# Second attention of a two-layer kernel: half-head scores over three PSUM banks, a second work bank, chunks written out

## Chip, cores and metric

The kernel runs on 1 core of one Trainium2 chip. The metric is the device time of the whole kernel in microseconds (us). Five queues run side by side and meet at semaphores: TensorE (PE), VectorE (DVE), ScalarE (ACT), GpSimd (POOL) and SyncE (SP), which only starts transfers here. Each takes its instructions strictly in the order in which they were written.

## What is computed

Two layers, each a cross-attention followed by a mixture of experts, all with a residual and a layer norm ahead. `x` is (4, 512, 128), the context (4, 154, 96). The part that matters here is the second layer's attention, 16 heads of width 8:

```python
q = (x @ Wq + bq).reshape(B, N, 16, 8)          # N = 512 tokens
k = (y @ Wk + bk).reshape(B, M, 16, 8)          # M = 154 context rows
v = (y @ Wv + bv).reshape(B, M, 16, 8)
p = softmax(q . k / sqrt(8))                    # per head, over M
o = p . v                                       # back to (B, N, 128)
x = x + relu(o @ W1 + b1) @ W2 + b2             # its end, an MLP
```

After it come a layer norm, a gate that gives each token 8 logits, and the second mixture of experts.

## The kernel before

The work of this attention goes in four chunks, one for each of the 4 batches of 512 tokens. A chunk has 16 heads in 4 groups of 4, so there are 64 head steps. On every queue `body(b, post, nxt)` writes one chunk; `chunks` writes chunk 0 and chunk 3 out and runs chunks 1 and 2 in a loop over a register (L444 to L449).

**One head.** TensorE makes the scores of 512 tokens in four products of 128 tokens by 154 columns (`score`, L1876). Two of the four are half a head and fill one PSUM bank of 512 columns: `scores` has two pairs of banks, 0 and 1 for even heads, 2 and 3 for odd ones. VectorE takes the negative maximum of each half (`scan`, L1741). ScalarE computes the exponentials with their sums, four instructions for a head (L1666). VectorE forms the reciprocal of the sums (`recip`, L1748), POOL multiplies (`norm_head`, L1536). One group later TensorE turns the normalised probabilities, four transposes into one of two turn banks (`turn_head`, L1896), VectorE copies the turn out (`turn_out`, L1752), and the last columns of a group's four heads make a fifth turn at the group's end. Two groups later TensorE multiplies the turns by the values (`mix`, L1906, bank 6).

**TensorE's order in a head step** (`body`, L1926): all scores of the next head; at a group's first step the mix of two groups ago; the turn of the head one group back; at a group's last step the fifth turn; then the step's events. The scores of half a head wait until the exponentials of the half four places back are done, whose bank they take:

```python
pe.wait_ge(probs1_ready, 32 * b + (8 * g + 2 * i + t // 2 - 3))
```

At a chunk's last step no scores are made; the next chunk's `body` begins with those of its first head.

**Events** (`layer1_slots`, L137) are single pieces of work placed in the head steps: Q0 to Q3 (a query product of three matmuls; ScalarE evacuates it, then VectorE makes the second half of its partitions from the same bank), K0 and K1 (keys of the next chunk), V and VR (values: the first 128 context rows, and the rest), and of the chunk before W1a, W1b and W2 (the MLP), XN (its layer norm turned), LT and LTT (logits). All go through one PSUM bank, `work1` (bank 7): each event's product waits until the event before it has been emptied (`work1_free`, L1840). ScalarE empties an event after the first half of the next head's exponentials (L1671 to L1674), VectorE at the end of its next step (L1777).

**VectorE's order in a step** (L1767 to L1786): scan of both halves, reciprocal of the head before, copy of the turn of the step before, events of the step before. The copies and events of a chunk's last step follow directly behind it, ahead of the next chunk's first scan.

After the chunks, the ends of chunk 3's events run inside the second mixture (`attention_end`, L2094 to L2100), in the same work bank; a search for a threshold uses that bank too (L2110, L2275).

Of the kernel before, what the change touches and what calls it, by code (L numbers as in the profile page):

```python
# [25 lines left out]
ALU = mybir.AluOpType  # L26
# [7 lines left out]
P = 128  # L34
# [119 lines left out]
def uses1_of(events):  # L154

    return {event: n + 1 for n, event in enumerate(events)}


def program(nc, a, out):
# [8 lines left out]
    with stack:  # L168
# [139 lines left out]
        scores = [psum[:, 2 * n:2 * n + 2, :].rearrange("p a (h j) -> p (a h) j", h=2) for n in range(2)]  # L308
# [6 lines left out]
        acc1, work1 = psum[:, 6, :], psum[:, 7, :]  # L315
# [76 lines left out]
        work1_ready = sem("work1_ready")  # L392
        work1_free = sem("work1_free")
# [1092 lines left out]
        FIRST_USES1, END_USES1 = uses1_of(LAYER1_FIRST), uses1_of(LAYER1_END)  # L1486
        n_first, n_one, n_each, n_last = [len(u) for u in (FIRST_USES1, USES1[0, 1], USES1[1, 1], USES1[1, 0])]

        def uses1_before(b):

            if isinstance(b, int) and b == 0:
                return n_first
            if isinstance(b, int) and b == BATCH:
                return n_first + n_one + n_each * (BATCH - 2) + n_last
            return (b - 1) * n_each + (n_first + n_one)
# [25 lines left out]
        def attention1_pool(pool):  # L1521
# [21 lines left out]
            def keep_logits(b, ready):  # L1543
                settled(pool)
                pool.wait_ge(work1_free, ready)
                nc.gpsimd.tensor_copy(logits_t[:, bass.ds(b, 1), :].rearrange("p a n -> p (a n)"), gate_rows[0:E1, :])\
                    .then_inc(logits_kept, 1)
# [15 lines left out]
            def body(b, post, nxt):  # L1563
                if post:
                    settled(pool)
                    pool.wait_ge(work1_free, uses1_before(b))
                    nc.gpsimd.tensor_copy(ctx_cur[:], ctx_all[:, bass.ds(b, 1), 0:C_KEY].rearrange("p a n -> p (a n)"))\
                        .then_inc(ctx_ready, 1)
                for g in range(GROUPS):
                    for i in range(GH):  # L1570
# [8 lines left out]
                        if post and (g, i) == (3, 1):  # L1579
                            keep_logits(b - 1, uses1_before(b) + USES1[post, nxt]["LT"])  # L1580
# [6 lines left out]
            def main(xa_end):  # L1587
                xa_ends.append(xa_end)
                chunks(pool, body)

            def end(event):
                if event == "rstd":
                    rstd(pool, 4 * BATCH, rstd_out)
                else:
                    keep_logits(BATCH - 1, uses1_before(BATCH) + END_USES1["LT"])
            return first, main, end

        def attention1_scalar(act):
# [5 lines left out]
            def use(event, b, uses, before):  # L1604

                n, kind = uses[event], event[0]
                held = first1[n - 1] if uses is FIRST_USES1 else work1
                if event in ("W2", "LT", "LTT"):
                    return
                if event == "XN":  # L1610
                    settled(act)
                act.wait_ge(work1_ready, before + n)
# [3 lines left out]
                elif kind == "K":  # L1616
# [4 lines left out]
                    last.then_inc(work1_free, 1)  # L1621
                elif event == "V":
                    nc.scalar.activation(v1_main[:].rearrange("p (i g s) -> p i g s", i=QUADS, g=GROUPS)[:, :, :, 0:DH1],
                                         held[:, 0:D].rearrange("p (i g d) -> p i g d", i=QUADS, g=GROUPS), ACT.Copy)\
                        .then_inc(work1_free, 1)
                elif event == "VR":
# [7 lines left out]
                    last.then_inc(work1_free, 1)  # L1634
# [842 lines left out]
```

## Time and profile before

| | us |
|---|---|
| median of 3 timed runs | 883.06 (880.73 to 883.77) |
| the profiled execution, its own time | 879.58 |
| its span, first to last instruction | 877.8 |
| ScalarE's first exponential of the second attention | 460.21 |
| that of the second, third and last chunk | 500.46, 548.08, 595.95 |

Time and span of the profiled execution differ by what lies around the instructions. Times in the rows are us from the start of the span, durations in us unless marked ns. A matmul's end is modelled, and successive matmuls overlap, so a row's end may lie behind the start of the next. A row that ends in "xN" is a run of N instructions, and square brackets give the idle time of the engine before it and what ended it.

### The profile page before, as it was taken

The page shows a single profiled execution, that of the slowest core. Times are in us where ns is not written, and L with a number is a line of the kernel's source. Part 1 is how long each engine was busy: PE and PEld are TensorE (multiplying, and loading weights), DVE is VectorE, ACT ScalarE, POOL GpSimd, SP SyncE. Part 2 cuts the span into 40 slices and gives each one's busy share as a digit, 9 for nine tenths or more (in the row PEclk, how much of TensorE's full clock was granted, in tenths as well). Part 3 has the DMA queues.
Part 4 walks back from the last instruction along what each step waited for, and adds up shares of the span by engine and source line. Part 5 has one row for each costly group of instructions (what it writes and reads, how often), then busy time and mean ns, then how long its engine had stood idle before and what let it go on. Part 6 is the DMA issues. An engine that isn't in the chain of part 4 may idle for free.

```text
span 877.8 us, 14688 instructions
## 1 busy us (share of the span) xinstructions
PE 782.6 (89%) x4105; PEld 583.6 (66%) x4105; DVE 593.6 (68%) x1443; ACT 542.7 (62%) x1665; POOL 450.0 (51%) x554
## 2 busy tenths in 40 slices
PE   8999899899998888999987787878877789999997
PEld 7776586677665666777766565555645566878785
DVE  2466657757482774867856777677747985868785
ACT  1366555646553563555558675857556666878785
POOL 1344434444434774656677674755544433645462
PEclk9699999999999998999996999999899998999999
DMA  9500002000000223333520000000000011212120
GB/s 208 184 1 1 1 2 93 6 0 1 1 1 3 73 87 128 116 104 110 196 91 1 1 1 1 0 0 1 1 1 0 1 47 53 73 54 81 36 69 25
DMA packets 18775, 40.67 MB, mean 46 GB/s; under 512 B 2656, under 2 KB 9056, under 8 KB 18336
## 3 DMA queue, kind: packets, MB, share of 16 engines
q1 hardware_dynamic: 16688, 36.81, 12.8%
q10 hardware_dynamic: 2032, 3.20, 1.5%
q8 instruction: 25, 0.41, 0.2%
q14 instruction: 30, 0.25, 0.1%
HBM read 38.76 MB, written 1.25 MB: 46 GB/s over the span
## 4 chain that ended last, share of the span: by engine, by line
PE 49%; DVE 16%; POOL 13%; issue 12%; ACT 6%; DMA 2%; SPq 1%; POOLq 1%; DVEq 0%; ACTq 0%
POOL h_lo L1380 7%; PE psum L484 6%; PE psum L486 5%; PE psum L485 5%; PE psum L1023 4%; PE psum L1021 3%; PE psum L1050 3%; PE psum L2070 3%; POOL probs L1540 3%; PE psum L2071 3%; PE psum L2072 3%; PE psum L1103 3%; DMA x_tok<-in_x 2%; ACT probs L1666 2%; PE psum L1029 1%
## 5 line engine op out<-in xcount | busy, mean ns | idle before, releaser
L1666 ACT ACTIVATE probs<-psum,neg_max 128x154 f32<-128x154 f32 x256 | 96.8, 405 | 41.4 <-DVE neg_max L1745 41.3
L1380 POOL TENSOR_TENSOR h_lo<-h,h_hi 128x512 fp32r<-128x512 f32 x68 | 87.7, 1291 | 51.3 <-ACT h_hi L1323 51.0
L2208 POOL TENSOR_TENSOR h_lo<-h,h_hi 128x512 fp32r<-128x512 f32 x48 | 64.0, 1334 | 71.7 <-ACT h_hi L2159 71.6
L663 ACT ACTIVATE probs<-psum,neg_max 128x150 f32<-128x150 f32 x256 | 94.9, 393 | 8.1 <-DVE neg_max L775 7.9
L2301 DVE TENSOR_TENSOR h<-psum,shares 128x512 f32<-128x512 f32 x96 | 65.3, 688 | 28.6 <-ACT psum L2149 27.6
L2149 ACT ACTIVATE psum<-psum,b_cols 128x512 f32<-128x512 f32 x96 | 63.2, 660 | 14.4 <-PE psum L486 12.2
L535 POOL TENSOR_TENSOR rests<-probs,rden 128x88 f32<-128x88 f32 x64 | 21.4, 334 | 95.7 <-DVE rden L803 95.7
L809 DVE COPY probs_t<-psum 128x512 f32<-128x512 f32 x64 | 43.1, 677 | 37.4 <-PE psum L1103 37.2
L537 POOL TENSOR_TENSOR probs<-probs,rden 128x512 f32<-128x512 f32 x64 | 66.6, 1041 | 0.0
L1540 POOL TENSOR_TENSOR probs<-probs,rden 128x512 f32<-128x512 f32 x64 | 66.6, 1040 | 0.0
L625 ACT ACTIVATE mixed_t<-psum 128x512 f32<-128x512 f32 x32 | 19.1, 597 | 74.1 <-PE psum L1023 74.1
L2159 ACT ACTIVATE h_hi<-h 128x512 fp32r<-128x512 f32 x96 | 59.8, 624 | 6.9 <-DVE h L2301 6.7
L1345 ACT ACTIVATE psum<-psum 128x512 f32<-128x512 f32 x64 | 37.2, 582 | 42.7 <-PE psum L486 42.2
L1447 DVE TENSOR_TENSOR gated<-psum,shares 128x512 f32<-128x512 f32 x64 | 44.0, 687 | 25.5 <-ACT psum L1345 25.1
L484 PE MATMUL psum<-xt_bhi,w_both 128*128 (+1 forms) x136 | 56.9, 419 | 4.5 <-ACT psum L1345 2.5
L1745 DVE TENSOR_REDUCE neg_max<-psum 128x2 f32<-128x308 f32 x128 | 54.7, 469 | 6.5 <-PE psum L1890 6.2
L775 DVE TENSOR_REDUCE neg_max<-psum 128x2 f32<-128x300 f32 x128 | 53.7, 460 | 7.5 <-PE psum L486 5.8
L1323 ACT ACTIVATE h_hi<-h 128x512 fp32r<-128x512 f32 x68 | 42.5, 626 | 26.2 <-DVE h L1452 21.0
L1539 POOL TENSOR_TENSOR rests<-probs,rden 128x104 f32<-128x104 f32 x64 | 23.0, 359 | 67.2 <-DVE rden L1750 66.8
L1666 ACT ACTIVATION_READ_ACCUMULATOR probs<-psum,neg_max 128x1 f32 x256 | 56.9, 222 | 0.0
L1890 PE MATMUL psum<-keys,q 128*128 128x154 f32 (+1 forms) x256 | 49.6, 315 | 8.0 <-ACT probs L1666 6.1
L1756 DVE COPY probs_t<-psum 128x512 f32<-128x512 f32 x64 | 42.8, 673 | 17.9 <-PE psum L1903 17.9
(260 smaller groups left out, 2340.4 us busy)
## 6 DMA issues: line engine op xcount, KB each, us to landing
shares<-share_dram SPq DMA_DIRECT2D x32, 512.0 KB, 3.6
shares<-share_dram SPq DMA_DIRECT2D x24, 256.0 KB, 3.3
raw<-in_w SPq DMA_DIRECT2D x2, 2048.0 KB, 11.2
raw<-in_w SPq DMA_DIRECT2D x1, 3264.0 KB, 12.9
share_first<-share_dram SPq DMA_DIRECT2D x8, 256.0 KB, 3.2
x_tok<-in_x SPq DMA_DIRECT2D x4, 256.0 KB, 15.6
out<-x_tok SPq DMA_DIRECT2D x4, 256.0 KB, 3.0
wq_t<-in_wq_t ACTq DMA_DIRECT2D x1, 512.0 KB, 3.9
```

The source lines that it names most:

```text
L484: nc.tensor.matmul(dst, w[0], x[0], start=True, stop=False)
L537: nc.gpsimd.tensor_tensor(rows[:, :, 0:MAIN], rows[:, :, 0:MAIN], r.to_broadcast([P, NT, MAIN]), ALU.mult)\
L663: last = nc.scalar.activation(probs[g % 2][:, head, t, :], scores0[t][:, h, :], ACT.Exp, bias=neg_max[g % 2][:, head, t:t + 1], accum_out= ...
L775: nc.vector.tensor_reduce(neg_max[g % 2][:, pair, t], scores0[t], AX.X, ALU.max, negate=True)\
L1380: nc.gpsimd.tensor_tensor(h0_lo[e % SPLITS][:], h0[e % 2][:], h0_hi[e % SPLITS][:].bitcast(F32), ALU.subtract)\
L1540: nc.gpsimd.tensor_tensor(rows[:, :, 0:MAIN], rows[:, :, 0:MAIN], r.to_broadcast([P, NT, MAIN]), ALU.mult)\
L1666: last = nc.scalar.activation(probs1[g % 2][:, i, t, :], scores[i % 2][:, t, 0:CTX], ACT.Exp, bias=neg_max[g % 2][:, i, t:t + 1], accum_ou ...
L1745: nc.vector.tensor_reduce(neg_max[g % 2][:, i, t], scores[i % 2][:, t, 0:CTX], AX.X, ALU.max, negate=True)\
L2149: nc.scalar.activation(dst, up1[u % 4], ACT.Gelu_apprx_tanh, bias=b1_cols[:, u:u + 1]).then_inc(gelu_done, 1)
L2159: nc.scalar.activation(h1_hi[u % 4][:], src[:], ACT.Copy).then_inc(h1_hi_done, 1)
L2208: engine.tensor_tensor(h1_lo[u % 4][:], src[u % 4][:], h1_hi[u % 4][:].bitcast(F32), ALU.subtract)\
L2301: nc.vector.tensor_tensor(h1[u % 4][:], act1_held[u % 2], shares1[:, e % RING1, :], ALU.mult).then_inc(h1_done, 1)
```

## The change

Only the second attention and what shares its banks is touched.

- `scores` becomes three single banks (0, 1, 2), each for half a head; half head number n, counted through all chunks, takes bank n mod 3. Scores of half a head wait for the exponentials of the half three places back.
- TensorE makes the first half of the next head's scores at the start of a step, as before, and the second half behind the step's turn (and so behind the mix at a group's start). When the next head begins a group, both halves are made at the start. VectorE scans the first half, copies the turn, scans the second half and forms the reciprocal; at a group's first step it scans both halves first.
- At a chunk's last step the next chunk's first scores are made, both halves; `body` of the later chunks no longer begins with scores.
- Bank 3 becomes a second work bank. Events take the banks in turn, each with its own pair of semaphores; the first five events, ahead of the stage, have a pair of their own. Waits that one bank's order had implied are written out (W2 for W1a, LT for XN, LTT for LT, V and VR at the mix of group 0). At the end of the attention all events use bank 7.
- The loop over chunks 1 and 2 is gone: all four chunks are written out on the four compute queues (`chunks1_each`).

```diff
+        bank = n % 2 if n < alternate else 1
...
-        scores = [psum[:, 2 * n:2 * n + 2, :].rearrange("p a (h j) -> p (a h) j", h=2) for n in range(2)]
+        scores = [psum[:, n, :].rearrange("p (h j) -> p h j", h=2) for n in range(3)]
...
-        acc1, work1 = psum[:, 6, :], psum[:, 7, :]
+        acc1, work1 = psum[:, 6, :], [psum[:, 3, :], psum[:, 7, :]]
...
+        def chunks1_each(body):
+
+            for b in range(BATCH):
+                body(b, *FORM1_OF[b])
...
-                        scan(b, g, i)
-                        if i:
-                            recip(b, g, i - 1)
-                        elif begun:
-                            recip(b, g - 1, GH - 1)
+                        scan(b, g, i, 0)
+                        if i == 0:
+                            scan(b, g, i, 1)
+                            if begun:
+                                recip(b, g - 1, GH - 1)
                         for args in turns:
                             turn_out(*args)
+                        if i:
+                            scan(b, g, i, 1)
+                            recip(b, g, i - 1)
...
-                if uses is not FIRST_USES1:
-                    pe.wait_ge(work1_free, before + (n - 1))
+                    bank, n = uses[0][event]
+                    dst, ready = work1[bank], work1_ready[bank]
+                    if bank == 0 and before[0] + n == 1:
+                        pe.wait_ge(first1_free, len(LAYER1_FIRST))
+                    elif before[bank] + n > 1:
+                        pe.wait_ge(work1_free[bank], before[bank] + n - 1)
...
+                n = half_head(b, g, i, half)
+                if n >= 3:
+
+                    pe.wait_ge(probs1_ready, n - 2)
...
-                score(b, 0, 0, uses, before)
+                if begins:
+                    for half in range(2):
+                        score(0, 0, 0, half)
                 for g in range(GROUPS):
                     for i in range(GH):
-                        if (g, i) != (GROUPS - 1, GH - 1):
-                            score(b, g + (i + 1) // GH, (i + 1) % GH, uses, before)
+                        step = 16 * b + GH * g + i + 1
+                        following = (step // 16, step // GH % GROUPS, step % GH)
+                        if step < 16 * BATCH:
+                            score(*following, 0)
+                            if following[2] == 0:
+                                score(*following, 1)
...
                         if not (begins and g == 0):
                             turn_head(b, g - 1, i)
-                            if i == GH - 1:
-                                turn_head(b, g - 1, GH)
+                        if step < 16 * BATCH and following[2]:
+                            score(*following, 1)
+                        if i == GH - 1 and not (begins and g == 0):
+                            turn_head(b, g - 1, GH)
                         for event in slots[g, i]:
                             use(event, b, uses, before)
...
+            pe.wait_ge(work1_free[0], uses1_before(BATCH)[0])
             attention_end("W1a")
```

## Rows read from the trace of the kernel before

**Rows 1.** The page, busy time of each engine: us, share of the span, instructions.

```profile
PE 782.6 (89%) x4105; PEld 583.6 (66%) x4105; DVE 593.6 (68%) x1443; ACT 542.7 (62%) x1665; POOL 450.0 (51%) x554
```

**Rows 2.** Busy time by stretch, chunks 0, 1 and 3 of the attention.

```profile
core 0: us, PE busy (x) PEld busy (x) DVE busy (x) ACT busy (x) POOL busy (x), PEclk, DMA share, GB/s
460.20:500.50 40.30, 29.75 (x179) 23.55 (x183) 28.77 (x72) 30.36 (x144) 28.62 (x38) 0.83 0.01 1
500.50:548.10 47.60, 38.54 (x245) 26.89 (x237) 35.01 (x91) 32.25 (x147) 29.54 (x40) 0.96 0.00 1
...
596.00:637.60 41.60, 34.52 (x218) 23.93 (x211) 30.57 (x84) 28.57 (x139) 23.32 (x35) 0.92 0.00 1
```

**Rows 3.** Waits, 459 to 640: waiter, waited for, us in total, times, longest.

```profile
ACT probs L1666 <- DVE neg_max L1745: 41.3, 30, 2.9
...
ACT q L1615 <- PE psum L486: 7.6, 6, 2.1
...
PE psum L1856 <- ACT v_main L1623: 5.1, 4, 2.0
...
PE psum L484 <- DVE q L1717: 5.0, 6, 0.9
...
PE psum L1849 <- DVE q L1717: 3.1, 3, 1.4
...
ACT v_rem L1631 <- PE psum L1856: 2.2, 4, 0.5
```

**Rows 4.** Order of time, boundary of chunks 1 and 2: start, us, engine, line.

```profile
546.81 0.68 DVE L1756 COPY probs_rt<-psum 128x512 f32<-128x512 f32 x1
...
547.41 0.18 DVE L1738 COPY logits<-psum 128x32 f32 x1
...
548.08 0.39 ACT L1666 ACTIVATE probs<-psum,neg_max 128x154 f32<-128x154 f32 x1 [1.96 <-DVE neg_max L1745]
548.19 1.07 PE L1913 MATMUL psum<-probs_t,v_main 128*32 128x512 f32 x8
```

**Rows 5.** Order of time, a query event behind a mix (chunk 1, Q3).

```profile
502.41 0.48 PE L484 MATMUL psum<-xt_a_hi,wq_hi 128*128 x1
...
503.38 0.69 ACT L1615 ACTIVATE q<-psum,cols 128x512 fp32r<-128x512 f32 x1 [0.59 <-PE psum L486]
...
504.10 0.76 DVE L1717 SCALAR_TENSOR_TENSOR q<-psum,cols,q 64x512 fp32r<-64x512 f32 x1 [0.73 <-ACT q L1615]
...
504.89 0.87 DVE L1745 TENSOR_REDUCE neg_max<-psum 128x2 f32<-128x308 f32 x2
```

**Rows 6.** Order of time, chunk 0's third group: a mix without an event.

```profile
480.20 1.06 PE L1913 MATMUL psum<-probs_t,v_main 128*32 128x512 f32 x8 [1.00 <-DVE probs_rt L1756]
...
480.74 0.16 DVE L1750 RECIPROCAL rden<-den 128x4 f32<-128x4 f32 x1
...
482.16 0.60 PE L1903 MATMUL psum<-ident,probs 128*128 128x128 f32 x4
482.51 0.65 PE L1890 MATMUL psum<-keys,q 128*128 128x154 f32 x4
482.79 0.69 DVE L1756 COPY probs_t<-psum 128x512 f32<-128x512 f32 x1 [1.89 <-PE psum L1903]
...
483.90 0.39 ACT L1666 ACTIVATE probs<-psum,neg_max 128x154 f32<-128x154 f32 x1 [1.84 <-DVE neg_max L1745]
```

**Rows 7.** Order of time, TensorE and ScalarE, the first steps of chunk 0.

```profile
458.14 0.80 PE L484 MATMUL psum<-xt_a_hi,wq_hi 128*128 128x512 f32 x1 [0.56 <-DVE x_tok L1427]
...
459.16 0.63 PE L486 MATMUL psum<-xt_a_hi,wq_lo 128*128 128x512 f32 x1
460.21 0.39 ACT L1666 ACTIVATE probs<-psum,neg_max 128x154 f32<-128x154 f32 x1 [2.52 <-DVE neg_max L1745]
...
460.95 0.39 ACT L1666 ACTIVATE probs<-psum,neg_max 128x154 f32<-128x154 f32 x1
...
462.40 0.71 ACT L1615 ACTIVATE q<-psum,cols 128x512 fp32r<-128x512 f32 x1
```

**Rows 8.** Order of time, POOL and VectorE, chunk 1's layer norm.

```profile
527.33 1.02 POOL L516 TENSOR_TENSOR rstd_out<-rstd_out,minus_half 128x4 f32<-128x4 f32 x1
...
528.38 1.11 DVE L700 TENSOR_SCALAR xn_out<-x_tok,moments,rstd_out 128x128 f32 x4 [1.87 <-POOL rstd_out L516]
```

More of the change, by code:

```diff
@@ L151, with uses1_of @@
 LAYER1_END = ["W1a", "W1b", "W2", "XN", "LT", "LTT"]
-def uses1_of(events):
-    return {event: n + 1 for n, event in enumerate(events)}
+def uses1_of(events, alternate=99):
+    at, counts = {}, [0, 0]
+    for n, event in enumerate(events):
+        bank = n % 2 if n < alternate else 1
+        counts[bank] += 1
+        at[event] = (bank, counts[bank])
+    return at, counts
 def program(nc, a, out):
@@ L1485, in program, with work1_done, half_head @@
         USES1 = {f: uses1_of(events) for f, events in FORMS1.items()}
-        FIRST_USES1, END_USES1 = uses1_of(LAYER1_FIRST), uses1_of(LAYER1_END)
-        n_first, n_one, n_each, n_last = [len(u) for u in (FIRST_USES1, USES1[0, 1], USES1[1, 1], USES1[1, 0])]
+        FORM1_OF = [(0, 1), (1, 1), (1, 1), (1, 0)]
+        FIRST_USES1 = {event: n + 1 for n, event in enumerate(LAYER1_FIRST)}
+        END_USES1 = uses1_of(LAYER1_END, 0)
         def uses1_before(b):
[L1491 to L1495, printed above, removed]
+            return [sum(USES1[FORM1_OF[n]][1][bank] for n in range(b)) for bank in range(2)]
+        def work1_done(eng, b, event, uses=None):
+            bank, n = (uses or USES1[FORM1_OF[b]])[0][event]
+            eng.wait_ge(work1_free[bank], uses1_before(b)[bank] + n)
+        def half_head(b, g, i, half):
+            return 32 * b + 8 * g + 2 * i + half
+        def chunks1_each(body):
+            for b in range(BATCH):
+                body(b, *FORM1_OF[b])
         heads_of = [[GH * i + g for i in range(QUADS)] for g in range(GROUPS)]
@@ L1709, in use @@
             def use(event, b, uses, before):
-                n, kind = uses[event], event[0]
-                held = first1[n - 1] if uses is FIRST_USES1 else work1
+                kind = event[0]
+                if uses is FIRST_USES1:
+                    held, free = first1[uses[event] - 1], first1_free
+                else:
+                    bank, n = uses[0][event]
+                    held, ready, free = work1[bank], work1_ready[bank], work1_free[bank]
                 if kind == "Q":
@@ L1822, in use @@
             def use(event, b, uses, before):
-                n, kind = uses[event], event[0]
+                kind = event[0]
                 def done(other):
-                    pe.wait_ge(work1_free, before + uses[other])
+                    work1_done(pe, b, other, uses)
                 if event == "V":
@@ L1836, in use @@
                     pe.wait_ge(xn1_ready, b)
[L1838 to L1840 removed]
+                elif event == "LT":
+                    done("XN")
+                elif event == "LTT":
+                    done("LT")
+                if uses is FIRST_USES1:
+                    dst, ready = first1[uses[event] - 1], first1_ready
+                else:
+                    bank, n = uses[0][event]
+                    dst, ready = work1[bank], work1_ready[bank]
[3 more added lines that the diff above has]
+                        pe.wait_ge(work1_free[bank], before[bank] + n - 1)
                 if kind == "Q":
@@ L1941, in body @@
                             if g == 2:
-                                pe.wait_ge(work1_free, before + uses["VR"])
+                                for event in ("V", "VR"):
+                                    work1_done(pe, b, event)
                             mix(b, g - 2)
@@ L2109, in mixture1_tensor @@
                         pe.wait_ge(counted, r + 1)
-                        nc.tensor.matmul(work1[:, 0:4], ones[:], counts[:], start=True, stop=True).then_inc(totalled, 1)
+                        nc.tensor.matmul(work1[1][:, 0:4], ones[:], counts[:], start=True, stop=True).then_inc(totalled, 1)
             for u in range(UNITS - DOWN_LAG, UNITS):
```

126 lines of the change are left out of this document (65 added, 61 removed).

## The prediction

> **What bounds the kernel now.** I read the page first, then busy time by stretch, then who waits for whom in the stage that the change touches, then that stage in order of time. The page gives TensorE as the fullest engine of the whole span, 89% [rows 1]. Over the second attention that is no longer the answer. Its four chunks take 40.3, 47.6, 47.9 and 41.6 us (the third is like the second), 177.4 together, and in the second chunk TensorE is busy 38.5 us, VectorE 35.0, ScalarE 32.3, POOL 29.5 [rows 2]. No engine is full: the stage is a ring. A head's scores (TensorE) are scanned for the maximum (VectorE), exponentiated (ScalarE), and the bank is then scored again, while the same three queues carry turns, their copies, the mixes and the events.
>
> The waits say where the ring is late: ScalarE stands 41.3 us in the stage for the scan's maximum; it waits 7.6 us in 6 places for TensorE's query product, and 2.2 us in 4 places for the small value product VR [rows 3]. TensorE has gaps of its own that end when a work bank is emptied: 5.0 us (next query product behind VectorE's half of the one before), 5.1 (VR behind ScalarE's copy of V) and 3.1 (a key product behind VectorE's half); the others are smaller [rows 3]. These 13.2 us are what the second bank can remove. Whether they are on the path is the question; for most of them the order on ScalarE and VectorE answers no. Of the 13 query products of the four chunks (Q3 four times, Q0 to Q2 three times) only 6 are waited for, the ones behind a mix [rows 3, 5]. The others lie ready before ScalarE gets to them, so TensorE being earlier there moves nothing: the chain runs exponential, ScalarE's half of the query, VectorE's half, scan, next exponential, and the change leaves that order.
>
> **What it removes.** (a) V and VR in different banks: ScalarE's wait for VR goes, 2.2 us over 4 chunks [rows 3]; behind it ScalarE has exponentials queued, so I count all of it: -2.2. (b) The waits of K0, K1, Q1, Q2, W1b and LTT for the work bank: 0, by the order just told; the cover is ScalarE's backlog of exponentials, and without it the price is rival 1. (c) The loop becomes written-out code. At the boundary between the two looped chunks the copies of the last turns end at 547.49, the logits' copy starts at 547.41, and the exponential comes at 548.08 after 1.96 us of idle ScalarE [rows 4]: VectorE goes without a pause from copy to copy, and no time is left that would be the loop's own. I take 0. The bound on the side of a gain is the 1.96 us at three boundaries (rival 2); on the other side no row prices longer code, and I allow 1 us in the range.
>
> (d) The next chunk's first scores are issued a step earlier. At the boundary the scan has to follow VectorE's two copies of the last turns and the logits' copy, as today, so the first exponential gains nothing. But the mix, which now begins at 548.19 because the scores of two heads stand ahead of it, can start when the last copy ends, 546.81 + 0.68 = 547.49, some 0.65 us earlier [rows 4]. That holds at the two boundaries with a logits event: -1.3.
>
> **What it adds.** Before, half a head waits for the half four places back; with three banks it waits for the half three places back. And at every step but a group's last, the second half of the next head is scored behind the turn, and at a group's start behind the mix too. A mix holds TensorE from 480.20 to 482.16, the turn until 482.51, four score products take 0.65, so half a head about 0.3 [rows 6].
>
> (e) A query event behind a mix. Now: query product 502.41 (behind mix and turn), ScalarE's half 503.38, VectorE's half 504.10, and the next scan has to wait for that [rows 5]. The half head in front of the event adds 0.3. Six such places (Q3 in chunks 1 to 3, Q0 in chunks 0 to 2): +1.8.
>
> (f) The first step of chunk 0. There Q3's product runs at 458.14, well ahead of the first exponential (460.21); its half of ScalarE starts at 462.40 [rows 7]. The second half of head 1 now stands in front of it on TensorE and waits for the first half's exponentials, which end as the next half starts, at 460.95. The half's products (some 0.4 there) and Q3's three, 1.65 us from 458.14 to 459.79 [rows 7], then end near 463.1: ScalarE's event is late by some 0.75, and VectorE's event, layer norm and scan stand behind it in order. +0.75.
>
> (g) Group starts with no event behind the mix. In chunk 0's third group the copy of the turn (482.79) precedes the scan, and head 10 begins its exponentials at 483.90 after 1.84 us of idle [rows 6]. Afterwards that place in time belongs to the second half of head 9. Head 10 comes one half later, 460.95 - 460.21 = 0.74 [rows 7], plus a reciprocal ahead of its scan, 0.16 [rows 6]: 0.9. Chunk 0's third and chunk 3's fourth group have this bare: +1.8. In chunks 1 to 3 the third group's is hidden by the next item, and the second group's by ScalarE's own wait for the mix's result.
>
> (h) The layer norm in chunks 1 to 3. VectorE's normalisation at 528.38 waits for POOL's reciprocal root, which ends then and stands behind the norm of a head, whose reciprocal VectorE issues [rows 8]. In the new order a copy of a turn (0.69 in [rows 6], some 0.6 to the next instruction) precedes that reciprocal; W2, which starts the norm, comes about 0.4 earlier because the VR wait is gone. Net +0.2, three times: +0.6. The turn of the result (XN) then stands behind a half head that waits for exponentials delayed by this same norm; ScalarE's evacuation of XN has two halves in front of it either way, and I count 0.3 each: +0.9.
>
> (i) The extra waits on TensorE's queue (two for V and VR, first-bank hand-over, bank 3 at the end) ask for events that are long past: 0; each would otherwise hold the turn and the event behind it. The search's products only change bank index: 0.
>
> Sum: -2.2 - 1.3 + 1.8 + 0.75 + 1.8 + 0.6 + 0.9 = +2.35 us. The profiled execution took 879.58 us (span 877.8 and 1.8 around it), so 881.9 for such a one. The three timed runs have a median of 883.06, 3.5 higher; I put the change on that: 885.4.
>
> **Rivals.**
> 1. *Bank waits are on the path.* TensorE is the fullest engine even here, 38.5 of 47.6 us [rows 2], so each gap closed could shorten the stage. Then 13.2 us go, with (d) 14.5, and (e) to (h) add 5.85: -8.65, 874.4. For it: with TensorE earlier, scores come earlier too. Against: ScalarE waits for a query product in 6 of 13 places, each behind a mix [rows 3]. The Trainium skill, Perfetto Trace Analysis, section Optimizing Tensor Performance, says that independent matmul groups should rotate through different PSUM banks, so that emptying one overlaps the next group's products; by that rule this rival would hold. The trace agrees with it for VR alone.
> 2. *Boundaries open.* If the first scan is handled ahead of the copies, 1.96 us [rows 4] go at three boundaries, in place of the 1.3: -5.9 - 2.2 + 5.85 = -2.2, 880.8. Against: VectorE takes instructions in order and its copies stand in front.
> 3. *Three banks bind everywhere.* If the penalty of (g) shows at all 14 mixes, as the ring has one half less of run-ahead and nothing absorbs it: 14 x 0.9 - 2.2 = +10.4, 893.5. It decides from the point where ScalarE has less than one mix, turn and half head (2.0 + 0.35 + 0.3 us) of exponentials ready; three halves are 3 x 0.74 = 2.2, four are 3.0. For it: that sum falls between the two. Against: at twelve of the 14 an event, the norm or ScalarE's wait for the mix already makes the ring wait.
>
> **How the numbers follow.** About 0.3%, 2.65 us, is what a measurement of this kernel can tell from none. The forecast, 0 to +5 us, has 0.50 (half within the bound, half slower); rival 1 0.17, rival 2 0.15 (it lies on the edge, half faster), rival 3 0.13; 0.05 for no effect at all, the gaps being hidden on both sides. Faster: 0.17 + 0.08 = 0.25. Same: 0.25 + 0.07 + 0.05 = 0.37. Slower: 0.25 + 0.13 = 0.38. The likeliest case's own range is 883 to 888; for 8 in 10 I reach half-way into rivals 1 and 3: 876 to 891.
>
> **What would show it.** The stage's four stretches at about +1.4, +0.5, -0.1 and +0.5 us of now (the terms by chunk). ScalarE's wait for VR gone; TensorE's waits for VectorE's query half gone, but its busy share of the stage not higher; ScalarE's 41.3 us behind the scan kept or grown; the first exponential of a chunk still about 2 us idle; at a mix, the second half of a head scored behind the turn and ScalarE idle until it. It is wrong if the looped chunks fall below 46 us (rivals 1, 2) or rise above 49.5 (rival 3), or if anything moves outside this stage.

## The result, and the profile after

The changed kernel takes 890.34 us in the median of 15 runs (885.74 to 893.71), the kernel before 881.13 in 15 runs beside them. The ratio is 1.0096 [1.0073, 1.012]: slower, by some 8.5 us. The profiled execution of after took 890.38 us (span 888.6), 10.8 more than that of before.

The page of after, busy time of each engine, and the stretches of chunks 0 to 3 of the second attention (us, then busy time of each engine, then the granted TensorE clock, 1 being 2.4 GHz and 0.5 being 1.2 GHz):

```profile
PE 792.5 (89%) x4105; PEld 591.7 (67%) x4105; DVE 596.7 (67%) x1443; ACT 543.6 (61%) x1665; POOL 450.6 (51%) x554
```

```profile
core 0: us, PE busy (x) PEld busy (x) DVE busy (x) ACT busy (x) POOL busy (x), PEclk, DMA share, GB/s
460.40:504.80 44.40, 36.28 (x182) 27.46 (x186) 29.64 (x73) 30.45 (x144) 28.88 (x38) 0.69 0.00 1
504.80:556.70 51.90, 42.76 (x252) 29.42 (x245) 35.50 (x91) 32.44 (x147) 29.62 (x40) 0.88 0.00 1
556.70:606.50 49.80, 41.77 (x253) 29.86 (x245) 35.81 (x91) 32.41 (x146) 29.63 (x40) 0.90 0.00 1
606.50:649.10 42.60, 33.97 (x222) 23.99 (x214) 31.46 (x85) 28.83 (x139) 22.59 (x35) 0.96 0.00 1
```

The same engines do the same number of instructions as in [rows 1]; TensorE is 9.9 us busier. The chunks of [rows 2] took 40.3, 47.6, 47.9 and 41.6 us; they take 44.4, 51.9, 49.8 and 42.6. That is 11.3 us more for the stage; the rest of the span is 0.5 us shorter. So nothing moved outside the stage. The clock's column fell in the first three chunks. At half clock for a share 2(1 - clock), the stretches hold 28 us of half clock before (0.17, 0.04, 0.04 and 0.08 of their lengths, twice) and 53 after.

Waits of after, 459 to 652: waiter, waited for, us in total, times, longest. Below them the two lines of before, 459 to 640, that answer to the second and the fourth.

```profile
ACT probs L1691 <- DVE neg_max L1773: 48.1, 32, 3.4
...
PE psum L1933 <- ACT probs L1691: 29.7, 35, 4.0
...
ACT q L1636 <- PE psum L493: 12.1, 7, 3.6
...
DVE xn_out L707 <- POOL rstd_out L523: 7.5, 3, 2.5
```

```profile
PE psum L1890 <- ACT probs L1666: 6.1, 15, 1.4
...
DVE xn_out L700 <- POOL rstd_out L516: 5.7, 3, 1.9
```

Against [rows 3]: ScalarE's wait for the small value product (2.2 us) is gone, and so is TensorE's for VectorE's half of the query (5.0). In their place TensorE waits 29.7 us instead of 6.1 for a score bank, ScalarE 48.1 instead of 41.3 for a maximum and 12.1 instead of 7.6 for a query product, and VectorE 7.5 instead of 5.7 in the layer norm.

Where the time went is read from the starts of ScalarE's exponentials: the first one of each of the 64 heads (numbered from 0 through all four chunks), counted from the stage's first, after less before. Each line is the growth of that lag over the heads named.

| place (heads, counted from 0) | forecast | after |
|---|---|---|
| chunk 0, first steps (0 to 5): (f) | +0.75 | +0.74 |
| V and VR, four times: (a) | -2.2 | -2.73 |
| chunk 0, second group and third group's start (6 to 10): (g) | +0.9 | +2.58 |
| chunk 0, Q0 (10 to 15): (e) | +0.3 | +1.42 |
| start of chunk 1 (16 to 18): (e) | +0.3 | +3.00 |
| starts of chunks 2 and 3: (d) and (e) | -0.7 | +0.50 |
| layer norms of chunks 1 to 3 (24 to 28, 40 to 44, 56 to 60): (h) | +1.5 | +4.14 |
| Q0 of chunks 1 and 2: (e) | +0.6 | +0.80 |
| chunk 3, fourth group: (g) | +0.9 | +0.05 |
| elsewhere | 0 | +0.8 |
| sum | +2.35 | +11.3 |

Two places show how such a line arises. **The layer norm**, VectorE, then POOL, then TensorE, chunk 1 of after:

```profile
532.14 0.47 DVE L1773 TENSOR_REDUCE neg_max<-psum 128x2 f32<-128x308 f32 x1
532.52 0.68 DVE L1784 COPY probs_t<-psum 128x512 f32<-128x512 f32 x1
533.12 0.46 DVE L1773 TENSOR_REDUCE neg_max<-psum 128x2 f32<-128x308 f32 x1
533.51 0.16 DVE L1778 RECIPROCAL rden<-den 128x4 f32<-128x4 f32 x1
536.19 1.12 DVE L707 TENSOR_SCALAR xn_out<-x_tok,moments,rstd_out 128x128 f32<-128x128 f32 x4 [2.52 <-POOL rstd_out L523]
537.22 0.47 DVE L1773 TENSOR_REDUCE neg_max<-psum 128x2 f32<-128x308 f32 x1
537.61 0.68 DVE L1784 COPY probs_t<-psum 128x512 f32<-128x512 f32 x1
538.21 0.47 DVE L1773 TENSOR_REDUCE neg_max<-psum 128x2 f32<-128x308 f32 x1
...
535.06 1.02 POOL L523 TENSOR_TENSOR rstd_out<-rstd_out,minus_half 128x4 f32<-128x4 f32 x1
...
538.63 0.71 PE L1933 MATMUL psum<-keys,q 128*128 128x154 f32 x2 [3.21 <-ACT probs L1691]
539.14 1.05 PE L1910 MATMUL psum<-ident,xn_out 128*128 128x128 f32 x4
```

POOL's reciprocal root waits behind the norm of a head, whose reciprocal (533.51) stands behind the copy (532.52) and the second scan. VectorE idles 2.52 us where it idled 1.87 in [rows 8], and then copies once more before the scan at 538.21. The turn of the norm's result (539.14) waits on TensorE behind a half head that has waited 3.21 us.

**The start of chunk 1**, TensorE, after, then before:

```profile
501.70 0.45 PE L1933 MATMUL psum<-keys,q 128*128 128x154 f32 x2 [0.93 <-ACT probs L1691]
...
504.40 1.94 PE L1954 MATMUL psum<-probs_t,v_main 128*32 128x512 f32 x8 [0.86 <-DVE probs_rt L1784]
506.26 2.08 PE L1956 MATMUL psum<-probs_rt,v_rem 128*128 128x512 f32 x2
508.13 1.06 PE L1944 MATMUL psum<-ident,probs 128*128 128x128 f32 x4
508.84 0.69 PE L1933 MATMUL psum<-keys,q 128*128 128x154 f32 x2
509.33 0.71 PE L491 MATMUL psum<-xt_a_hi,wq_hi 128*128 128x512 f32 x1
```

```profile
500.09 1.07 PE L1913 MATMUL psum<-probs_t,v_main 128*32 128x512 f32 x8 [0.68 <-DVE probs_rt L1756]
501.09 1.13 PE L1915 MATMUL psum<-probs_rt,v_rem 128*128 128x512 f32 x2
502.05 0.60 PE L1903 MATMUL psum<-ident,probs 128*128 128x128 f32 x4
```

From the mix's first product to the turn it is 3.73 us after and 1.96 before. The clock of that stretch of after, same columns as the chunks above, is 1.2 GHz throughout:

```profile
503.42:510.25 6.83, 5.97 (x20) 2.88 (x19) 3.26 (x9) 2.34 (x12) 1.67 (x3) 0.50 0.00 0
```

1.77 us of the 3.00 are the slower mix, 0.49 the half head in front of the query product; the rest I put on the turn and the product, which run at half clock too.

### The profile page after: what moved, and what is told of

It is laid out like the page before. It is cut to its first block, busy times and chain, and to the rows that moved or that the text cites. A ratio compares the mean times of both kernels' runs of the same rounds, so it can differ in the third digit from the quotient of the medians.

```text
span 888.6 us, 14234 instructions
## 1 busy us (share of the span) xinstructions
PE 792.5 (89%) x4105; PEld 591.7 (67%) x4105; DVE 596.7 (67%) x1443; ACT 543.6 (61%) x1665; POOL 450.6 (51%) x554
## 4 chain that ended last, share of the span: by engine, by line
PE 53%; DVE 18%; issue 9%; POOL 8%; ACT 8%; DMA 2%; SPq 1%; POOLq 0%; DVEq 0%; ACTq 0%
POOL h_lo L1387 6%; PE psum L491 6%; PE psum L493 5%; PE psum L492 5%; PE psum L1030 4%; ACT probs L1691 3%; PE psum L1028 3%; PE psum L1057 3%; PE psum L2120 3%; PE psum L2122 3%; PE psum L2121 3%; PE psum L1110 3%; PE psum L1944 2%; DMA x_tok<-in_x 2%; PE psum L1954 2%
## 5 line engine op out<-in xcount | busy, mean ns | idle before, releaser
L1691 ACT ACTIVATE probs<-psum,neg_max 128x154 f32<-128x154 f32 x256 | 97.1, 403 | 49.1 <-DVE neg_max L1773 48.1
L1387 POOL TENSOR_TENSOR h_lo<-h,h_hi 128x512 fp32r<-128x512 f32 x68 | 88.0, 1295 | 48.4 <-ACT h_hi L1330 48.1
L1933 PE MATMUL psum<-keys,q 128*128 128x154 f32 x256 | 61.0, 332 | 32.3 <-ACT probs L1691 29.7
L2352 DVE TENSOR_TENSOR h<-psum,shares 128x512 f32<-128x512 f32 x96 | 65.5, 689 | 29.7 <-ACT psum L2200 28.7
L1933 PEld LDWEIGHTS psum<-keys,q 128*128 128x128 f32 x256 | 45.3, 220 | 51.2 <-ACT probs L1691 39.1
L816 DVE COPY probs_t<-psum 128x512 f32<-128x512 f32 x64 | 43.3, 679 | 37.5 <-PE psum L1110 37.2
L1773 DVE TENSOR_REDUCE neg_max<-psum 128x2 f32<-128x308 f32 x128 | 59.3, 470 | 8.4 <-PE psum L1933 7.7
## 6 DMA issues: line engine op xcount, KB each, us to landing
raw<-in_w SPq DMA_DIRECT2D x2, 2048.0 KB, 11.3
```

The costliest lines, as they stand in the source:

```text
L1387: nc.gpsimd.tensor_tensor(h0_lo[e % SPLITS][:], h0[e % 2][:], h0_hi[e % SPLITS][:].bitcast(F32), ALU.subtract)\
L1691: last = nc.scalar.activation(probs1[g % 2][:, i, t, :], held, ACT.Exp, bias=neg_max[g % 2][:, i, t:t + 1], accum_out=den[g % 2][:, i, t:t ...
L1773: nc.vector.tensor_reduce(neg_max[g % 2][:, i, 2 * half:2 * half + 2], scores[n % 3][:, :, 0:CTX], AX.X, ALU.max, negate=True).then_inc(sc ...
L1933: last = nc.tensor.matmul(scores[n % 3][:, t % 2, 0:CTX], q1[:, i, P * t:P * t + P], keys1[:, key_slot(b), heads_of[g][i], :], start=True, ...
L2352: nc.vector.tensor_tensor(h1[u % 4][:], act1_held[u % 2], shares1[:, e % RING1, :], ALU.mult).then_inc(h1_done, 1)
```

## The experiments

My theory after the result: the new order on TensorE and VectorE costs most, and the ring with one bank less costs little by itself. The rivals: the shorter ring is the cost; the second bank, the scores ahead or the written-out chunks are; TensorE's clock is.

**The ring and the order.** First the kernel before with only the wait for the half three places back, and its order untouched.

```diff
...
-                    if t % 2 == 0 and not first_use:
-                        pe.wait_ge(probs1_ready, 32 * b + (8 * g + 2 * i + t // 2 - 3))
+                    if t % 2 == 0 and not (begins and 8 * g + 2 * i + t // 2 < 3):
+                        pe.wait_ge(probs1_ready, 32 * b + (8 * g + 2 * i + t // 2 - 2))
```

> The kernel before, with the one edit that half a head's scores wait for the exponentials three halves back instead of four (banks and order untouched). If the shorter run-ahead alone is the cost (rival 3), it shows here: +6 to +10 us. If the cost is where the second half stands in TensorE's order, this does little: 0 to +2 us, TensorE's waits for exponentials growing only ahead of the turn. If the granted clock is the cost, it goes with the time that the stage spends at the lower clock (30.7 us before, 54.6 us in the changed kernel): small gaps ahead of each turn and mix would add some, +1 to +4 us.

898.03 us, ratio 1.0204 [1.0162, 1.0246]: far slower than the whole change. TensorE at the start of its chunk 1:

```profile
500.43 0.71 PE L1889 MATMUL psum<-keys,q 128*128 x2 [2.00 <-ACT probs L1666]
501.07 1.94 PE L1912 MATMUL psum<-probs_t,v_main 128*32 128x512 f32 x8
502.94 2.08 PE L1914 MATMUL psum<-probs_rt,v_rem 128*128 128x512 f32 x2
```

The mix has to wait behind a half head that waits 2.00 us for the exponentials three places back, and then runs at half clock. The three chunk starts lose 4.6, 4.3 and 3.2 us. So with all scores at the top of a step the short ring does bind; with the change's order it costs far less (below).

Next the order alone: the kernel before with its four score banks and its wait four places back, but with the second half behind the turn on TensorE and the changed order on VectorE.

```diff
...
+                        if more and following[1]:
+                            score(b, *following, 1, uses, before)
+                        if i == GH - 1 and not (begins and g == 0):
+                            turn_head(b, g - 1, GH)
...
+                        scan(b, g, i, 0)
+                        if i == 0:
+                            scan(b, g, i, 1)
...
                         for args in turns:
                             turn_out(*args)
+                        if i:
+                            scan(b, g, i, 1)
+                            recip(b, g, i - 1)
```

> The kernel before with four banks and the wait four halves back, but the second half of the next head scored behind the turn (and the mix), and VectorE's order of the changed kernel. If the order is the cost: nearly all of what the score scheme costs, +5 to +9 us. If the shorter ring is: 0 to +2 us. By my own sum (terms e, g and h without the first step): about +5.

888.8 us, 1.009 [1.0055, 1.0124]: as much as the whole change loses, with no bank taken away. And both together, the three-back wait added to that order:

```diff
...
-                        pe.wait_ge(probs1_ready, 32 * b + (8 * g + 2 * i + half - 3))
+                        pe.wait_ge(probs1_ready, 32 * b + (8 * g + 2 * i + half - 2))
```

> Both edits together on the kernel before: the whole score scheme of the change, still with one work bank, the loop and no score ahead of a chunk. By my sum +5.9 us (the terms added, without a and d). If the clock or an undersized placement term makes up what the change cost beyond the sum, +10 to +13 us, of which the second work bank and the scores ahead give some 3 back. If the second work bank and the written-out chunks cost something themselves, below +8.5.

888.53 us, 1.0085 [1.0056, 1.0115]: by the times no difference. In the profiles the shorter ring shows at two places. One is the first steps of chunk 0: head 2 is 0.86 us late in this kernel and in after, and 0.01 in the four-bank one. That is (f). The other is the three layer norms: they lose 4.05 us here and 2.62 in the four-bank kernel. VectorE adds the result of W2, from which the norm is made, later; chunk 1 with four banks, then with three:

```profile
526.12 0.69 DVE L1722 TENSOR_TENSOR x_tok<-psum,x_tok 128x512 f32 x1 [0.20 <-PE psum L1867]
```

```profile
530.06 0.69 DVE L1722 TENSOR_TENSOR x_tok<-psum,x_tok 128x512 f32 x1 [0.60 <-PE psum L1867]
```

Together that is some 2.3 us for the third bank, less than the two times can separate. The profiled execution with three banks was the longest of its nine (894.57), so its trace is read at these places and not in sum.

The order was then split into its two halves, four banks each time. VectorE's alone:

```diff
+                        scan(b, g, i, 0)
+                        if i == 0:
+                            scan(b, g, i, 1)
...
+                        if i:
+                            scan(b, g, i, 1)
+                            recip(b, g, i - 1)
```

> The kernel before with VectorE's order of the changed kernel alone (scan of the first half, copy of the turn, scan of the second half, reciprocal); TensorE's order and the four banks as before. The kernel with both orders was +0.9%. If VectorE's order is the larger part (the norm in three chunks, 2.6 us, and the second scan behind the copy at steps where VectorE is late): +3 to +5 us. If it is TensorE's order: 0 to +2.

883.56 us, 1.0036 [1.001, 1.0061]. TensorE's alone:

```diff
...
-                            score(b, g + (i + 1) // GH, (i + 1) % GH, uses, before)
+                            score(b, *following, 0, uses, before)
+                            if following[1] == 0:
+                                score(b, *following, 1, uses, before)
...
+                        if more and following[1]:
+                            score(b, *following, 1, uses, before)
```

> The kernel before with TensorE's order of the changed kernel alone (second half of the next head behind the turn and the mix), four banks, VectorE scanning both halves first as before. If the place behind the mix is what costs: +3 to +6 us. A VectorE that waits for the second half ahead of its copy holds the copies and so the next mix; if that is the case, more than the +0.9% of both orders together.

884.69 us, 1.0042 [1.0014, 1.0071]; its profiled execution was the shortest of its twelve, 879.2. Each costs, and the two add up, within their intervals, to what they cost together. By the exponentials' starts VectorE's order loses 1.0, 1.0 and 1.1 us at the three norms, TensorE's 0.14, 0.14 and 0.22; at chunk 0's third group (heads 7 to 10) it is 1.38 and 0.85.

**The other parts.** The kernel before with its chunks written out on the four queues (TensorE's lines shown):

```diff
-                chunks(pe, body)
+                for n in range(BATCH):
+                    body(n, *((0, 1), (1, 1), (1, 1), (1, 0))[n])
```

> The kernel before with its four chunks of the second attention written out instead of the loop, nothing else. Forecast 0 (within 1 us); if longer code or its fetching costs, +2 us or more, seen as gaps without a releaser at the starts of chunks 2 and 3.

879.72 us, 0.9975 [0.9942, 1.0008]: no difference that this measurement can tell. Its trace shows a small gain at the one place where the loop turned back. TensorE there, before (first line: the gate's turn) and written out:

```profile
546.23 0.66 PE L1873 MATMUL psum<-ident,gate_rows 128*128 128x128 f32 x4 [0.42 <-DVE q L1717]
547.03 1.24 PE L1890 MATMUL psum<-keys,q 128*128 x8
```

```profile
544.77 0.66 PE L1876 MATMUL psum<-ident,gate_rows 128*128 128x128 f32 x4 [0.43 <-DVE q L1719]
545.18 1.10 PE L1893 MATMUL psum<-keys,q 128*128 128x154 f32 x8
```

From the turn's start to the scores it is 0.80 us with the loop, 0.41 without. The mix behind them comes that much earlier, and head 34 gains 0.46.

The changed kernel with all its events in bank 7:

```diff
-        USES1 = {f: uses1_of(events) for f, events in FORMS1.items()}
+        USES1 = {f: uses1_of(events, 0) for f, events in FORMS1.items()}
...
-            pe.wait_ge(work1_free[0], uses1_before(BATCH)[0])
```

> The changed kernel with all events in one work bank again (bank 7), the rest of the change kept. If the second bank gives what term (a) says, it is slower than the changed kernel by 2 us (some 891 to 893 beside 881). If bank waits are on the path (rival 1), slower by 8 or more. If the second bank gives nothing that can be seen, the same ratio as the changed kernel (1.0096) within its interval.

890.92 us, 1.0113 [1.0077, 1.0149], against 1.0096 [1.0073, 1.012] with two banks. In the trace ScalarE waits for VR again, 2.4 us in 4 places:

```profile
ACT v_rem L1652 <- PE psum L1898: 2.4, 4, 0.8
```

The direction is that of (a), but the intervals overlap. Rival 1 wanted 14.5 us from the bank and the boundaries; the difference of the two ratios is 1.5 us, which these times do not tell from none.

The changed kernel with a chunk's first scores at its own start:

```diff
-                if begins:
-                    for half in range(2):
-                        score(0, 0, 0, half)
+                for half in range(2):
+                    score(b, 0, 0, half)
...
-                        if step < 16 * BATCH:
+                        if step % 16:
                             score(*following, 0)
...
-                        if step < 16 * BATCH and following[2]:
+                        if step % 16 and following[2]:
                             score(*following, 1)
```

> The changed kernel, but each chunk makes its first head's scores at its own start, as before. Term (d) says the scores ahead give 1.3 us, so this would be slower by that. The other theory: with three banks the scores ahead make TensorE stand for the last head's exponentials ahead of the turns, its clock falls and the first mix of the chunk runs slowly; then this is faster than the changed kernel, by 1 to 3 us, mostly in chunk 1.

890.89 us, 1.0118 [1.0077, 1.0159]: no gain from issuing ahead can be told. At the second boundary head 34 gains 0.36 in this kernel and 0.36 in after, so the scores ahead give nothing there.

The changed kernel with the second half ahead of the mix in groups 1 to 3:

```diff
-                            if following[2] == 0:
+                            if following[2] == 0 or (g and i == 0):
                                 score(*following, 1)
...
-                        if step < 16 * BATCH and following[2]:
+                        if step < 16 * BATCH and following[2] and not (g and i == 0):
                             score(*following, 1)
```

> The changed kernel, but at the first step of groups 1 to 3 the second half of the next head is scored ahead of the mix instead of behind mix and turn. If the place behind the mix is the main cost (terms e and g, 3 Q0 places and the bare groups), 3 to 6 us come back: ratio near 1.005. If the waits in front of every turn and the layer norm (h) are the main cost, less than 1.5 us come back. If the lower clock is the cause, the gain goes with the time at the lower clock and not with the groups' starts.

889.96 us, 1.0109 [1.0074, 1.0144]: the 1.005 that was to be seen if the place behind the mix were the main cost lies below this interval.

Last, the only gain of the change without its bank. The kernel before, V and VR made as one event in two column ranges of bank 7:

```diff
-        (1, 0): ["V", "VR"], (1, 1): ["W1a"] * post, (1, 2): ["W1b"] * post, (1, 3): ["W2"] * post,
+        (1, 0): ["V"], (1, 1): ["W1a"] * post, (1, 2): ["W1b"] * post, (1, 3): ["W2"] * post,
...
-                        last = nc.tensor.matmul(dst[RPAD * i:RPAD * i + RPAD, 0:D], ctx_cur[:, C_ALL:C_ALL + RPAD], wv1[:],
+                        last = nc.tensor.matmul(dst[RPAD * i:RPAD * i + RPAD, D:2 * D], ctx_cur[:, C_ALL:C_ALL + RPAD], wv1[:],
```

> The kernel before, with V and VR as one event: both products go into different columns of the one work bank back to back, and ScalarE copies both out, so that no product waits for the copy of V. It prices term (a) without any other part of the change: -2.2 us (ratio 0.9975), its wait in the waits view gone. If term (a) is hidden by something else, 0.

876.39 us, 0.9962 [0.9941, 0.9982]: 3.3 us faster than before, and better than both kernels. ScalarE at chunk 0's values:

```profile
470.86 0.34 ACT L1623 ACTIVATE v_main<-psum 128x128 f32<-128x128 f32 x1
471.02 0.79 ACT L1630 ACTIVATE v_rem<-psum 32x32 f32<-32x32 f32 x4
```

No wait stands between the two any more. The other gaps of TensorE that a second bank would close are still there, and the kernel is faster all the same. One of these waits:

```profile
PE psum L484 <- DVE q L1716: 5.0, 6, 0.9
```

**Two sizes.** The changed kernel with VectorE's reciprocal ahead of the copy at the norm's step and both scans ahead of the copy one step later, in chunks 1 to 3:

```diff
+                        early = post and (g, i) in ((2, 1), (2, 2))
+                        if (g, i) == (2, 1) and early:
+                            recip(b, g, i - 1)
+                        if i == 0 or (g, i) == (2, 2) and early:
+                            scan(b, g, i, 1)
...
-                        if i:
+                        if i and not ((g, i) == (2, 2) and early):
                             scan(b, g, i, 1)
+                        if i and not ((g, i) == (2, 1) and early):
                             recip(b, g, i - 1)
```

> The changed kernel with VectorE's order altered at two steps of chunks 1 to 3: at the layer norm's step the reciprocal goes ahead of the copy of the turn, at the next step both scans do. By the heads' starts in the profiles so far the norm costs the changed kernel 1.4 us in each of three chunks, of which I put 0.6 on the reciprocal and 0.25 on the scan behind the copy: -2.6 us, ratio near 1.007, and the pitch of the heads 9 to 11 of a chunk shorter by 0.85. If the norm's cost is TensorE's half head in front of XN instead, nothing is gained.

887.73 us, 1.0058 [1.0028, 1.0089]. VectorE at chunk 1's norm:

```profile
528.48 0.16 DVE L1778 RECIPROCAL rden<-den 128x4 f32<-128x4 f32 x1
528.57 0.66 DVE L1784 COPY probs_t<-psum 128x512 f32<-128x512 f32 x1
...
531.16 1.11 DVE L707 TENSOR_SCALAR xn_out<-x_tok,moments,rstd_out 128x128 f32<-128x128 f32 x4 [1.56 <-POOL rstd_out L523]
532.19 0.86 DVE L1773 TENSOR_REDUCE neg_max<-psum 128x2 f32<-128x308 f32 x2
```

The idle time is 1.56 instead of 2.52 us, and the three norms lose 1.2 us by the exponentials' starts instead of 4.14. That is 2.9 us less at the norms; the ratios say 3.3 us less for the kernel. The two intervals still overlap, from 1.0073 to 1.0089.

The changed kernel with eight products that nothing reads, in the two long waits of TensorE in chunk 0:

```diff
+                                for _ in range(5):
+                                    nc.tensor.matmul(turn[1], wq1[0][:, 0, :], row(xt_a[0], 0), start=True, stop=True)
...
+                        if begins and (g, i) == (0, 2):
+                            for _ in range(3):
+                                nc.tensor.matmul(turn[1], wq1[0][:, 0, :], row(xt_a[0], 0), start=True, stop=True)
```

> The changed kernel with eight products of 128x512 that nobody reads (into a turn bank that is not yet used) in TensorE's two long waits at the start of chunk 0 (4.0 and 1.8 us). If the granted clock adds to the cost, the stage's first stretch at the lower clock (23.9 us) gets shorter, chunk 0's first mix (3.6 us with its wait in the profile) runs at the full clock, and chunk 0 ends 1 to 2 us earlier. If the clock does not matter there, chunk 0 keeps its 44.3 us or grows by the products.

889.17 us, 1.012 [1.0076, 1.0164]: not better. The profiled execution, the shortest of its six (885.55), has chunk 0 at clock 0.78 and 43.3 us, where after has 0.69 and 44.4:

```profile
453.90:497.20 43.30, 35.40 (x185) 26.47 (x189) 29.31 (x72) 30.40 (x143) 28.82 (x38) 0.78 0.00 1
```

The mix of its third group still ran mostly at half clock (1.74 us for the eight products that take 1.06 at full clock), and its chunk 1 lost 1.9 us at the start. What the clock costs in the mean of many executions this could not settle. The Trainium skill, Perfetto Trace Analysis, section Matmul Optimizations, advises matmuls that run back to back in batches, because the engine's power follows its use; filling these two waits brought no time in this kernel.

## Why the prediction went as it did

The forecast had the sign and some of the terms, but the difference is 8.5 us where it had 2.35. The measured time lies within its range, 876 to 891, at the far end, above the likeliest case's own 883 to 888. That is owed to the width of the range, which reached half-way to rival 3, and not to the terms. By its own test it was wrong: the looped chunks were to stay under 49.5 us and take 51.9 and 49.8, and the chunks grew by 4.1, 4.3, 1.9 and 1.0 us where it had +1.4, +0.5, -0.1 and +0.5.

*Right.* (a): the lag falls by 0.68 four times in after, at the head behind V and VR, where the kernels with the new order and one work bank show nothing; the merged event shows it alone. (b): nothing that can be told from 0, by the one-bank kernel and by TensorE's waits in the merged one; rival 1 is out. By the Trainium skill, Perfetto Trace Analysis, section Optimizing Tensor Performance, groups should rotate through different banks so that emptying one overlaps the next; here that held for VR alone, and two column ranges of one bank did the same. (f): 0.74 for 0.75, and the four-bank kernels, at 0.02 or less, show that it is the third bank. (i): no such wait appears.

*Right in sum, wrong in parts: (c) and (d).* At the boundary of chunks 1 and 2 the forecast was -0.65 + 0.3 = -0.35, and the trace has -0.36. But the kernel without scores ahead has the same -0.36, and the written-out kernel before -0.46. The gain is the loop's, on TensorE's queue, where I had read only VectorE's for (c); (d) gives nothing. At chunk 3's start it isn't there (+0.86). Both together are too small to time.

*The step that failed first: (h).* It was put at 1.5 and measured 4.14. I let a copy of 0.6 stand ahead of the reciprocal, took off 0.4 for an earlier W2, and counted 0.3 for the late turn. VectorE's idle grew by 0.65 instead of 0.2, and W2 came later, not earlier: VectorE adds its result 2.1 us behind the start of head 24's exponentials in after and 1.8 in before. And I left out the scan of the second half, which stands behind the copy one step later and holds the next exponential. Most of it is the order: putting the two instructions back removes 2.9 of the 4.14, and VectorE's order alone, at four banks, loses 3.1 at the norms, both orders 2.62. The rest is the third bank: with it the norms lose 4.05, or 3.8 to 4.4 in the other kernels with both orders as in after, and W2's result comes 2.2 us behind head 24's start instead of 1.8. The sum had priced the third bank at the first steps of chunk 0 alone.

*The step behind it.* "The change leaves that order" was said of exponential, ScalarE's half, VectorE's half, scan, exponential. It does not: a copy of 0.6 us now stands between the two scans of a head, and a turn and a mix between its two score halves. I priced that at the places where something already waited, (e) and (g), and took the others as hidden. (g) had +0.9 in chunk 0, the price of one half head and a reciprocal. Heads 6 to 10 lost 2.58 there, 1.22 with both orders at four banks, 1.38 with VectorE's alone and 0.89 with TensorE's. So the term was too small even without what the clock adds there (below). In chunk 3's fourth group the same 0.9 was 0.05; what hid it there no run shows.

*A term that the sum did not have: the clock.* The half head in front of a query product was put at 0.3. Where TensorE ran at full clock that is about what it costs: the extra half head of after's chunk 2 takes 558.81 - 558.54 = 0.27. But three places ran at either clock in kernels whose order on TensorE there is that of after:

| place (heads) | after | others with half clock there | without |
|---|---|---|---|
| start of chunk 1 (16 to 18) | 3.00 | 1.87 and 1.87 | 0.22 or 0.23, six kernels |
| chunk 0, Q0 (10 to 15) | 1.42 | 1.41 to 1.87, five kernels | 0.38 (filled waits) |
| chunk 0, second group and third group's start (6 to 10) | 2.58 | 2.34 to 2.71, four kernels | 1.38 (no scores ahead), 1.22 (four banks) |

In the last row all were at half clock at head 6; what differs is whether it lasted through the mix. From head 6's first exponential to head 10's, after and then the kernel without scores ahead, which has the same instructions there (columns as above):

```profile
475.88:486.78 10.90, 9.49 (x47) 6.90 (x46) 7.09 (x18) 6.36 (x34) 9.97 (x13) 0.68 0.00 2
```

```profile
477.46:487.17 9.71, 7.70 (x47) 5.65 (x46) 6.91 (x18) 6.37 (x34) 9.23 (x11) 0.89 0.01 2
```

Against the kernels without, the three places hold 2.8, 1.0 and 1.2, some 5 us of the 11.3 in the profiled execution. Every kernel with the changed order on both engines shows 47 to 58 us of half clock in the stage; before has 28, each order alone 36 and 35.

For the medians the clocks of all executions give an estimate. In the 66 of the kernel before that ran beside the experiments the mean clock of the span lay between 0.942 and 0.959, its median at 0.950, and the time fell with it, by 5.9 us for each 0.01 (correlation -0.90). The 15 of the changed kernel have a median of 0.940. By that slope some 6 of the 8.5 us go with the clock. No run changed the clock alone, and a low clock can also be a sign of the waits that lengthen an execution, so this stays an estimate: the order brings the loss, and how much of it by way of the clock is not shown.

*Rival 3* came nearest in size (+10.4), by another mechanism. It said three banks bind at all mixes. Four banks with the new order lose the same 0.9%, and three banks with the old order 2.0%: the ring can bind, but with the new order the traces show it at the first steps and the norms, some 2.3 us.

## What to carry to other kernels

Before a bank is spent to end a wait, look at who waits at the other end of it: of 13.2 us of TensorE's gaps only the 2.2 that ScalarE felt were seen to be worth anything, and sharing one bank's columns got them for nothing. A reordering of an in-order queue is priced at every place where an instruction comes behind one that it used to precede, on each queue by itself, and the cover that one claims for the other places ("hidden by the next item") is looked up there, not assumed. A stage whose engines wait for each other is also a stage in which TensorE may run at half clock, so a term that rests on a matmul's length is given at both lengths.

## What was not expected of the hardware

The same step can run at either clock. The kernel with the norm's order mended has the same products in the same order at chunk 1's start, with nearly the same idle times before them:

```profile
499.83 0.45 PE L1938 MATMUL psum<-keys,q 128*128 128x154 f32 x2 [0.94 <-ACT probs L1691]
...
502.52 1.06 PE L1959 MATMUL psum<-probs_t,v_main 128*32 128x512 f32 x8 [0.86 <-DVE probs_rt L1784]
503.52 1.12 PE L1961 MATMUL psum<-probs_rt,v_rem 128*128 128x512 f32 x2
504.48 0.60 PE L1949 MATMUL psum<-ident,probs 128*128 128x128 f32 x4
```

Its mix takes 1.96 us to the turn, that of after 3.73. And half clock need not cost much: the written-out kernel's chunk 0 ran at clock 0.77 against 0.83 before, 18.8 us of half clock in 40.8 instead of 13.7 in 40.3, and is 0.6 us longer.

```profile
457.70:498.50 40.80, 31.13 (x179) 24.83 (x183) 28.83 (x72) 30.43 (x143) 28.60 (x38) 0.77 0.00 1
```

In these traces it cost where a mix, or a mix and a query product, stood in front of what the ring was waiting for, and little elsewhere.
